# Graph attention stack: two inputs' transposes by VectorE blocks and DMA instead of TensorE

**Profile.** One profiled execution on the slowest core, in us unless ns is written; L12 is line 12 of the kernel. 1 busy time (PEld: TensorE's weight loads), 2 busy tenths in 40 slices (PEclk: granted clock), 3 DMA queues, 4 the chain that ended last, 5 costly groups with the idle time before them and its releaser, 6 DMA issues.

```text
span 535.2 us, 15990 instructions; the slowest of 8 cores (532.6 to 535.2 us)
## 1 busy us (share of the span) xinstructions
PE 521.1 (97%) x5160; PEld 483.8 (90%) x5160; DVE 465.7 (87%) x1268; ACT 476.2 (89%) x1765; POOL 298.4 (56%) x482
## 2 busy tenths in 40 slices
PE   8999999999999999999999999999999999999993
PEld 8989989999999999999999999999999999998772
DVE  3576898989989999989999899898989889899986
ACT  4666899998899999999998999998899799999893
POOL 0035637574565576665655655667565528577652
PEclk9999999999999999999999999999999999999997
DMA  7985012220211210102101010001100111000001
GB/s 194 229 255 135 2 33 76 76 61 3 61 47 31 59 33 21 34 29 61 32 31 32 18 31 18 32 32 32 31 18 16 33 32 33 16 19 15 19 32 61
DMA packets 19266, 27.06 MB, mean 51 GB/s; under 512 B 3504, under 2 KB 18736, under 8 KB 19184
## 3 DMA queue, kind: packets, MB, share of 16 engines
q1 hardware_dynamic: 19184, 26.03, 17.4%
HBM read 19.44 MB, written 6.29 MB: 48 GB/s over the span
## 4 chain that ended last, share of the span: by engine, by line
PE 86%; DMA 5%; ACT 5%; issue 1%; DVE 1%; SPq 1%; POOL 1%; POOLq 0%; ACTq 0%; DVEq 0%
PE W L601 12%; PE W L602 12%; PE W L603 12%; PE W L764 7%; PE W L592 5%; PE W L594 5%; PE W L593 5%; PE S L682 5%; PE W L778 4%; PE W L703 4%; PE W L754 4%; PE S L689 4%; DMA xT<-in_xT 3%; ACT L L909 2%; PE W L721 2%; PE W L788 2%
## 5 line engine op out<-in xcount | busy, mean ns | idle before, releaser
L909 ACT ACTIVATE L<-W,mG 128x128 f32<-128x128 f32 x384 | 141.3, 418 | 2.7 <-DVE mG L1089 2.1
L1185 POOL TENSOR_TENSOR pT<-pT,rT 128x384 f32<-128x384 f32 x64 | 53.6, 855 | 99.6 <-DVE rT L1007 99.5
L909 ACT ACTIVATION_READ_ACCUMULATOR L<-W,mG 128x1 f32 x384 | 98.0, 259 | 0.0
L1080 DVE COPY_PREDICATED_SCALAR W<-nota,masked 128x512 f32 x96 | 70.9, 744 | 11.0 <-ACT W L898 10.5
L1201 POOL TENSOR_TENSOR hw<-th,rows 128x768 f32<-128x768 f32 x32 | 59.1, 1845 | 37.7 <-ACT th L893 37.0
L860 ACT ACTIVATE pT<-S,mT 128x128 f32<-128x128 f32 x192 | 69.5, 404 | 1.0 <-DVE mT L1000 0.8
L1089 DVE TENSOR_REDUCE mG<-W 128x4 f32<-128x512 f32 x96 | 65.1, 681 | 1.1
L917 ACT ACTIVATE ptG<-W 128x512 f32<-128x512 f32 x96 | 59.6, 638 | 5.5 <-PE W L764 5.2
L898 ACT ACTIVATE W<-W 128x512 f32<-128x512 f32 x96 | 57.2, 619 | 1.1 <-PE W L754 0.8
L764 PE MATMUL W<-ident,L 128*128 128x128 f32 x384 | 57.1, 274 | 0.8 <-ACT L L909 0.5
L1000 DVE CUSTOM_DVE_ANT_0 S<-S,nota 128x128 f32<-128x128 f32 x192 | 49.9, 316 | 1.7 <-PE S L682 1.6
(11 more groups left out here) (167 smaller groups left out, 1877.7 us busy)
## 6 DMA issues: line engine op xcount, KB each, us to landing
x<-in_x SPq DMA_DIRECT2D x16, 192.0 KB, 3.5
mid<-tail SPq DMA_DIRECT2D x16, 192.0 KB, 2.4
x<-mid SPq DMA_DIRECT2D x16, 192.0 KB, 2.6
out<-tail SPq DMA_DIRECT2D x16, 192.0 KB, 2.0
xT<-in_xT SPq DMA_DIRECT2D x13, 192.0 KB, 3.5
ws<-in_L_gnn_Wq SPq DMA_DIRECT2D x6, 192.0 KB, 5.6
ws<-in_L_gnn_Wk SPq DMA_DIRECT2D x6, 192.0 KB, 6.2
ws<-in_L_gnn_Wv SPq DMA_DIRECT2D x6, 192.0 KB, 7.0
```

The costliest lines, as they stand in the source:

```text
L909: done = av(L[:, v % NL, a, :], bank[f"logits{t}", v][:, i * 128:(i + 1) * 128], ACT.Exp, bias=mG[:, v % NG, a:a + 1], accum_out=lG[:, v % ...
L1080: vec.copy_predicated(four(bank[f"logits{t}", v][:, :]), nota[:, v % GRAPHS, :].unsqueeze(1).to_broadcast([128, GB, 128]), masked[:, :].un ...
```

**Timings so far.**

| | before |
|---|---|
| time, median of 3 | 536.73 us (536.7 to 537.36) |
| profiled execution | 537.1 us, span 535.2 us |
| PE busy | 521.1 us (97%) |
| ACT busy | 476.2 us (89%) |
| DVE busy | 465.7 us (87%) |
| POOL busy | 298.4 us (56%) |
| chain that ended last | PE 86%, DMA 5%, ACT 5% |
| DMA | 27.06 MB, mean 51 GB/s |

**Task.**

```python
x = layernorm(x + mha(x, adj, L0))     # 6 heads of 64: softmax over masked scores
x = layernorm(x + gat(x, adj, L1))     # 12 heads of 32, tanh terms, gate
x = layernorm(x + mha(x, adj, L2))
x = layernorm(x + gat(x, adj, L3))     # x: (128 graphs, 128 nodes, 384), float32

# mha: q, k, v = x@Wq+bq, x@Wk+bk, x@Wv+bv; softmax(q k^T / 8 + mask) v @ Wf + bf
# gat: h = x@W; th = tanh(h); attn[i,j] = leaky(th.w_src[i] + th.w_dst[j]), masked softmax
#      o = elu(attn h + b); gate = sigmoid(x @ H_w.T + H_b); gate*o + (1-gate)*x
```

**Change tried.**

- y of units 4 to 28: VectorE transposes each 32x32 block of y into `yb`; a DMA stores `yb` to DRAM and a second one loads it with the blocks in their places, 384 bytes at a time, into `yT`. ScalarE makes the high part from it and GpSimd, no longer VectorE, the low part. Units 0 to 3 and 29 to 31 stay with TensorE, which transposes a copy of y with its columns in the new order (a second write of the norm).
- x of units 16 to 31: in the same way from the tail of units 0 to 15 (`x_blocks`, `turn_x`, `load_x_T`). The low parts of x from unit 4 on are GpSimd's.
- The features land in another order over the partitions, so the rows of six weights are reordered on the host.
- Weights lie by blocks of 128 output columns, so that the first projections wait for a block of columns, not for the whole weight. Two staging buffers in place of three.
- All five orders of steps are new. The order of TensorE has 16 x_T and 25 y_T steps fewer, and 23 `warm` steps in place of 56.

```diff
-WSLOTS, NSTAGE, BANKS = 8, 3, 6
+WSLOTS, NSTAGE, BANKS = 8, 2, 6
+SOON, LATE, EARLY = 4, UNITS - 3, 4
...
+        y_turns = lambda v: SOON <= v < LATE
+        y_by_PE = lambda v: v + 1 - (LATE - SOON if v >= LATE else 0)
+        y_low = lambda v: (g_yTl, v - SOON + 1) if y_turns(v) else (d_yTl, y_by_PE(v))
+        yb_read = lambda v: (s_yb, 16 * (v - SOON + 1)) if y_turns(v) else (p_yT, y_by_PE(v))
+        x_low = lambda v: (d_xTl, v + 1) if v < EARLY else (g_xTl, v - EARLY + 1)
+        x_turned, y_turned = turned
+        blocks_T = lambda ap: ap.rearrange("(q r) (b n) -> (r b) q n", q=4, b=4)
+        by_q = lambda ap: ap.rearrange("p (q n) -> p q n", q=4)
+        by_t = lambda ap: ap.rearrange("p (q t c) -> p t q c", q=4, t=KT)
+        nodes = lambda ap: ap.rearrange("p t (q c) -> p t q c", q=4)
...
             def load_x_T(v):
...
                 if v >= NXT:
-                    sp.wait_ge(d_xTl, v - (NXS if v >= NTAIL + NXS else NXT) + 1)
-                dma(x_T_tile(v), I["xT"][v]).then_inc(s_xT[v % NXT], 16)
+                    sp.wait_ge(*x_low(v - (NXS if v >= NTAIL + NXS else NXT)))
+                if half(v):
+                    sp.wait_ge(s_xb, 16 * (v - GRAPHS + 1))
+                    dma(by_q(xT[:, (v - NTAIL) % NXS, :]), blocks_T(x_turned[v - GRAPHS])).then_inc(s_xT[v % NXT], 16)
+                else:
+                    dma(x_T_tile(v), I["xT"][v]).then_inc(s_xT[v % NXT], 16)
+
+            def turn_x(v):
+                sp.wait_ge(d_xb, v + 1)
+                dma(x_turned[v], xb[:, :]).then_inc(s_xb, 16)
+
+            def turn_y(v):
+                sp.wait_ge(d_yb, v + 1)
+                dma(y_turned[v], yb[:, :]).then_inc(s_yb, 16)
+
+            def load_y_T(v):
+                sp.wait_ge(s_yb, 16 * (v - SOON + 1))
+                if v > SOON:
+                    sp.wait_ge(g_yTl, v - SOON)
+                dma(by_q(yT[:, :]), blocks_T(y_turned[v])).then_inc(s_yT, 16)
...
-            def x_T(v):
-                if v == GRAPHS:
-                    pe.wait_ge(s_ident, 16)
-                pe.wait_ge(s_x[v % NX], 16 * (v // NX + 1))
-                if ("x_T", v) in freed:
-                    pe.wait_ge(*freed["x_T", v])
-                ps = bank["x_T", v]
-                for t in range(KT):
-                    done = tr(ps[:, t * 128:(t + 1) * 128], x[:, v % NX, t * 128:(t + 1) * 128], ident[:, :])
-                done.then_inc(p_xT, 1)
-
             def q_T_01(v):
-                pe.wait_ge(d_xTl, v + 1)
-                if v % GRAPHS < 2:
-                    weights_in(6 * half(v) + 1)
+                pe.wait_ge(*x_low(v))
                 if ("q_T_01", v) in freed:
                     pe.wait_ge(*freed["q_T_01", v])
                 ps = bank["q_T_01", v]
                 for f in range(2):
+                    if v % GRAPHS < 2:
+                        pe.wait_ge(d_wl[f], 6 * half(v) + 1)
                     done = pair_T(ps[:, f * 256:(f + 1) * 256], Wq, v, f)
                 done.then_inc(p_q01, 2)
...
             def y_T_high(v):
-                act.wait_ge(p_yT, v + 1)
                 if v >= NYT:
                     act.wait_ge(p_h, v - NYT + 1)
                     act.wait_ge(p_g, v - NYT + 1)
-                av(yTh[:, v % NYT, :, :], t3(bank["y_T", v]), ACT.Copy).then_inc(a_yTh, 1)
+                if y_turns(v):
+                    act.wait_ge(s_yT, 16 * (v - SOON + 1))
+                    av(nodes(yTh[:, v % NYT, :, :]), by_t(yT[:, :]), ACT.Copy).then_inc(a_yTh, 1)
+                else:
+                    act.wait_ge(p_yT, y_by_PE(v))
+                    av(yTh[:, v % NYT, :, :], t3(bank["y_T", v]), ACT.Copy).then_inc(a_yTh, 1)
...
+            def y_blocks(v):
+                dve.wait_ge(d_y, v + 1)
+                dve.wait_ge(*yb_read(v - 1))
+                vec.transpose(yb[:, :], y[:, v % NY, :]).then_inc(d_yb, 1)
...
+            def x_blocks(v):
+                dve.wait_ge(d_res, v + 1)
+                if v > 0:
+                    dve.wait_ge(s_xb, 16 * v)
+                vec.transpose(xb[:, :], tail[:, v % NTAIL, :]).then_inc(d_xb, 1)
...
+            def x_T_low(v):
+                pool.wait_ge(a_xTh, v + 1)
+                s = v % NXT
+                if half(v):
+                    g.tensor_tensor(nodes(xTl[:, :, s, :]), by_t(xT[:, (v - NTAIL) % NXS, :]), nodes(xTh[:, :, s, :]), ALU.subtract).then_inc(g_xTl, 1)
+                else:
+                    g.tensor_tensor(xTl[:, :, s, :], x_T_tile(v), xTh[:, :, s, :], ALU.subtract).then_inc(g_xTl, 1)
+
+            def y_T_low(v):
+                pool.wait_ge(a_yTh, v + 1)
+                g.tensor_tensor(nodes(yTl[:, v % NYT, :, :]), by_t(yT[:, :]), nodes(yTh[:, v % NYT, :, :]), ALU.subtract).then_inc(g_yTl, 1)
...
         if a.shape == (D, D):
-            a = a.reshape(KT, 128, D).transpose(1, 0, 2)
+            if name.endswith(("gnn_W", "H_w")) or name in ("L2_gnn_Wq", "L2_gnn_Wk", "L2_gnn_Wv"):
+                a = a.reshape(4, KT, 32, D).transpose(1, 2, 0, 3)
+            a = a.reshape(KT, 128, KT, 128).transpose(1, 2, 0, 3)
```

More of the change, by code:

```diff
@@ L30 @@
[L30 to L34, removed]
@@ new lines @@
+gat_probs_T1@9:5 src_dst@10:4 context@12:3 gat_probs_T2@9:1 v_proj@14:4 logits0@10:1 logits2@10:2 logits1@10:3
+k_T_01@15:5 out_proj@12:4 h_proj@11:0 probs_T0@13 gat_probs_T2@10:2 probs_T1@13 gate_proj@11:5 v_proj@15:2
+gat_probs_T0@10:0 scores@14 weighted_T@9:1 context@13:3 src_dst@11:1 o_back@9:0 gat_probs_T1@10:4 v_proj@16:2
+out_proj@13:3 logits1@11:5 probs_T0@14 logits2@11:0 weighted_T@10:1 logits0@11:4 probs_T1@14 h_proj@12:2
+gate_proj@12:1 scores@15 context@14:5 gat_probs_T1@11:3 q_T_01@17:1 src_dst@12:0 gat_probs_T2@11:2 o_back@10:4
@@ new lines @@
+v_proj@25:2 gat_probs_T1@20:5 probs_T1@24 logits2@21:4 gat_probs_T2@20:3 logits0@21:5 probs_T0@24 out_proj@23:1
+weighted_T@20:3 scores@25 logits1@21:4 gat_probs_T2@21:3 v_proj@26:0 h_proj@22:3 context@24:2 gat_probs_T0@21:1
+q_T_01@27:0 gate_proj@22:1 src_dst@22:5 o_back@20:4 qk_T_2@27:3 gat_probs_T1@21:1 logits2@22:5 logits0@22:2
+logits1@22:4 probs_T0@25 probs_T1@25 out_proj@24:0 k_T_01@27:3 h_proj@23:1 scores@26 context@25:0 weighted_T@21:3
+gat_probs_T2@22:4 gate_proj@23:5 v_proj@27:2 o_back@21:3 src_dst@23:4 gat_probs_T0@22:0 gat_probs_T1@22:1
@@ new lines @@
+out_proj@25:5 probs_T1@26 logits1@23:2 logits2@23:3 probs_T0@26 v_proj@28:4 context@26:0 weighted_T@22:1 scores@27
+logits0@23:4 h_proj@24:2 q_T_01@29:5 gate_proj@24:1 out_proj@26:2 gat_probs_T2@23:3 o_back@22:1 gat_probs_T0@23:4
+src_dst@24:5 gat_probs_T1@23:0 qk_T_2@29:3 h_proj@25:5 logits2@24:4 logits0@24:0 logits1@24:3 probs_T0@27
+weighted_T@23:1 probs_T1@27 k_T_01@29:5 gat_probs_T2@24:1 context@27:2 scores@28 src_dst@25:4 o_back@23:5
+gate_proj@25:1 v_proj@29:4 gat_probs_T0@24:0 logits2@25:1 out_proj@27:2 probs_T1@28 logits1@25:4 logits0@25:5
@@ new lines @@
+gat_probs_T1@24:0 probs_T0@28 h_proj@26:3 scores@29 context@28:0 weighted_T@24:1 gat_probs_T2@25:2 gate_proj@26:3
+v_proj@30:1 o_back@24:5 src_dst@26:4 gat_probs_T1@25:2 k_T_01@31:3 gat_probs_T0@25:2 logits2@26:0 probs_T1@29
+logits1@26:4 logits0@26:3 probs_T0@29 qk_T_2@31:5 h_proj@27:2 out_proj@28:1 q_T_01@31:0 context@29:3 weighted_T@25:5
+scores@30 src_dst@27:1 gat_probs_T0@26:0 gate_proj@27:2 o_back@25:4 gat_probs_T1@26:5 logits0@27:3 logits2@27:0
+gat_probs_T2@26:2 out_proj@29:1 logits1@27:5 probs_T1@30 probs_T0@30 v_proj@31:4 scores@31 context@30:2
@@ new lines @@
+elu_exp@8 weight_high1@8 context_high@12 gat_probs_T_out1@9 gat_probs_T_out2@9 att_exp0@13 y_T_high@11 leaky2@10
+att_exp1@13 leaky1@10 k_out_01@15 leaky0@10 gat_exp4@10 gat_exp5@10 gate_tanh@10 h_tanh@11 weight_high2@9
+gat_probs_T_out2@10 gat_exp0@10 probs_T_out0@13 probs_T_out1@13 gat_exp1@10 gat_exp2@10 weight_high1@9
+gat_probs_T_out0@10 gat_exp3@10 weight_high0@9 weighted_T_out@9 att_exp0@14 context_high@13 att_exp1@14 elu_exp@9
+weight_high0@10 gat_probs_T_out1@10 gate_tanh@11 y_T_high@12 leaky1@11 leaky2@11 leaky0@11 probs_T_out0@14
@@ new lines @@
+weighted_T_out@10 gat_exp2@11 h_tanh@12 probs_T_out1@14 gat_exp3@11 x_T_high@18 gat_exp0@11 weight_high1@10
+gat_exp4@11 gat_exp5@11 context_high@14 gat_exp1@11 gat_probs_T_out1@11 gate_tanh@12 x_T_high@19 att_exp1@15
+gat_probs_T_out2@11 att_exp0@15 elu_exp@10 leaky2@12 q_out_01@17 y_T_high@13 leaky1@12 k_out_01@17 gat_exp4@12
+gat_exp5@12 leaky0@12 h_tanh@13 gat_probs_T_out0@11 probs_T_out1@15 probs_T_out0@15 gat_exp2@12 qk_out_2@17
+gat_exp0@12 weight_high2@10 gat_exp1@12 gat_exp3@12 weighted_T_out@11 att_exp0@16 context_high@15 att_exp1@16
@@ new lines @@
+gat_probs_T_out1@12 elu_exp@11 gat_probs_T_out0@12 y_T_high@14 x_T_high@20 weight_high1@11 weight_high0@11 leaky0@13
+leaky2@13 gat_probs_T_out2@12 probs_T_out0@16 probs_T_out1@16 h_tanh@14 gat_exp0@13 gat_exp4@13 gat_exp1@13
+gat_exp5@13 weighted_T_out@12 leaky1@13 weight_high2@11 gate_tanh@13 att_exp0@17 gat_probs_T_out0@13 att_exp1@17
```

(102 more changed lines are left out.)

645 lines of the change are left out of this document (288 added, 357 removed).

**Forecast.** TensorE was taken to bound 60 to 490 us, with ScalarE next at 407 us, so at most 23 us gained; two thirds, 15 us, plus 1 us at the start gave 536.7 - 16 = 521 us, range 510 to 537.

**Effect.** The edit cost 0.6% of the run time.

The changed kernel takes 540.39 us (median of 4, 539.38 to 541.06) against 536.72 us before; the ratio is 1.006, with a 95% interval of 1.0037 to 1.0084. It is slower, by about 3.2 us by the ratio, where 16 us less were forecast, and the time lies outside the stated range.

A forecast was written before the change was run, and what follows sets the result against it.

The forecast's parts named there:

- 75 and 48 transposes at 275 and 274 ns are 33.8 us: Transposes of y and x taken off TensorE: 20.6 + 13.2 = 33.8 us less, leaving its 430 us stretch about 396 us.
- TensorE sets the pace, with ScalarE 26 us behind it: Between 60 and 490 us TensorE, busy 429.7 of 430 us, was taken as the limit; ScalarE was busy 403.9 us.
- The two thirds of 23 us: Share of the at most 23 us gain (430 - 407, ScalarE becoming the limit) expected as shorter time: 15 us.
- VectorE ends slightly lower: VectorE loses 53 subtractions (about 31 us), gains 41 block transposes (19 us at 465 ns) and seven second norms (5 us).
- 1 us gained at the start: At the start, first matmuls wait for only a third of a weight's columns: 1 us saved.
- ScalarE's copies from SBUF at 582 ns: ScalarE's 41 high-part copies read SBUF at 582 ns against 508 and 503 from PSUM: 3 us more, 407 us needed.
- GpSimd's 53 subtractions at about 1.0 us: Low-part subtractions moved to GpSimd: 53 us more, some 66% busy, not a limit by itself.
- Late landings could cost 1 us for each tile, 544 us: Strongest slower case: late 384-byte DMAs stall in-order engines about 1 us per each of 41 tiles; slower given 0.14.

**Why the prediction was wrong.**

The forecast was 521 us, from 34 us less of TensorE's work of which half would become time. Measured was a ratio of 1.006, some 3 us slower. The main cause has two parts. First, in this kernel an engine's freed time is mostly not time: TensorE's transposes were worth 13.4 us of its time, and the orders turned about a fifth of such relief into a shorter run (1.9 us of 10.5, the interval allows 0.6 to 3.2), so some 2 us were to be had. Second, the new start loses more than that: in the traces ScalarE has done its first 70 us of work 5.4 us later than before, while the rest of the kernel takes 2.8 us less. By the runs, the old start put back gave 2.5 us, and the added work taken away, mostly VectorE's, 2.4 us.

- **75 and 48 transposes at 275 and 274 ns are 33.8 us.** Wrong by 2.5 times. 275 ns is how long one is drawn, from its start to its modelled end. Its neighbours overlap it: three of y began at 188.26 us and the next matmul at 188.59. The distance of starts is 109 ns, which makes 13.4 us for 123. The group's own busy time said part of it: 96 of them in 15.9 us is 166 ns each, not 275. By the Trainium skill, "TensorE: Matmul & The Clock Gate", Part 2, step 5 (NX overlap), the next matmul streams in while the one before it drains. The trace agrees: 0.49 us for three, where one is drawn 0.27 us.
- **TensorE sets the pace, with ScalarE 26 us behind it.** The step that failed. With two of three such transposes left out in the old orders and no other work changed, 10.5 us less of TensorE gave a ratio of 0.9964, 1.9 us. With 9.4 us less of ScalarE in the old orders the ratio was 1.0006. Neither of the two alone set the pace, though TensorE was drawn busy 99.9% of the middle; VectorE was not relieved in the old orders. By an estimate from the starts of matmuls, TensorE's waits grew from 68 to 75 us when its work was cut, and to 81 us in the change. That fixed orders over several engines hand a wait from one to the next fits this, but no run shows it by itself. The two thirds of 23 us had no measurement behind them.
- **VectorE ends slightly lower.** It ended 4.0 us higher (469.7 against 465.7). A block transpose took 569 and 562 ns, not 465, the norms written a second time 6.9 us, not 5, and the norm of the tail grew by 3.7 us in all, which the sum did not have. With all added work cut away (VectorE down to 455.8 us) the ratio was 1.0016 in place of 1.006, so the added work costs some 2.4 us, mostly VectorE's as far as the runs tell.
- **1 us gained at the start.** The wrong sign. By 100 us ScalarE was 5.3 us of work behind the kernel before. With the old order of the steps of the first 66 us put into the changed kernel (with it a third staging buffer for the weights, and four subtractions back on VectorE) the ratio was 1.0014, 2.5 us less than the change. The third staging buffer alone gave 1.0049, no difference that could be told. What the start loses is paid at the end unless the middle gains it back: with ScalarE's work cut in the old orders, the one core whose ScalarE had waited 5.7 us for a landed input at 36 us took 539.6 us, the other seven 533.2 to 534.6.
- **ScalarE's copies from SBUF at 582 ns, GpSimd's 53 subtractions at about 1.0 us.** Right: 582 and 580 ns, and 1024 ns. That the length of GpSimd's work is no limit was right too: with its subtractions cut to 266 ns the ratio stayed at 1.0066.
- **Late landings could cost 1 us for each tile, 544 us.** It did not happen. The stores landed after 1.9 us and the loads after 2.7 us, ScalarE waited 1.7 us in all, and without any wait for them the ratio was 1.0068. The time ended on the other side by a way that the prediction did not name.

The parts add up roughly, if they are taken as independent, which was not tried: TensorE's relief -2.4 us (1.9 scaled from 10.5 to 13.4), the start +2.5, the added work +2.4, together +2.5 of the 3.2 us measured; the rest lies within the intervals. Which step of the start's order loses the time stays open: the one wait that stands out, 2.8 to 4.8 us of ScalarE at 43 to 47 us for a load of the input that was issued behind a weight's, became shorter with the third staging buffer, and the time stayed. Why ScalarE is 2.6 us slower between 450 and 490 us stays open too. Beside the mean of the cores their spread grew: spans of 532.8 to 539.2 us after, 532.6 to 535.2 before, and the slowest one is the metric.

**What to carry to other kernels.**

Take what an instruction costs a pipelined engine from the distance of starts in a timeline, not from its mean duration; the mean times the count came out 2.5 times too high here. An engine that is drawn busy 97 to 100% can still be following the others: cut some of the suspected work in the unchanged orders (2% of TensorE's was enough here), and see what the time does, before work is moved off it. When the orders of all engines are made anew, compare the first 100 us and the last 100 us by themselves, since a start that falls behind needs a faster middle to be made good.

**What the hardware showed that was not expected.**

The clock of TensorE fell in the start. On the slowest core after, TensorE waited 1.97 us for GpSimd's division, and in the window after that the granted clock was 0.57 on average. The timeline around the wait, and the windows (the granted clock is the third number from the end):

```profile
25.97 0.28 PE L637 MATMUL W<-xTh,w1l 128*128 128x256 f32 x1
28.22 1.54 PE L723 MATMUL S<-ident,pT 128*128 128x128 f32 x6 [1.97 <-POOL pT L1248]
29.41 0.56 PE L635 MATMUL W<-xTh,w0h 128*128 128x256 f32 x1
29.77 0.41 PE L636 MATMUL W<-xTl,w0h 128*128 128x256 f32 x1
```

```profile
24.00:28.00 4.00, 2.26 (x18) 2.05 (x18) 1.39 (x10) 2.41 (x9) 1.85 (x2) 1.00 0.97 310
28.00:32.00 4.00, 3.78 (x19) 3.78 (x20) 0.00 (x0) 2.21 (x6) 1.39 (x3) 0.57 0.76 247
32.00:36.00 4.00, 4.00 (x56) 3.55 (x55) 2.34 (x11) 3.49 (x11) 0.77 (x1) 1.00 0.13 29
```

It was at the lower of its two levels, 1.2 GHz, for 3.4 us at 28 to 33 us, on three of the eight cores after and on none before, and matmuls of 256 columns are drawn 0.41 us long there and 0.28 us just before. Their spans were 539.0, 537.8 and 539.2 us, but a core without it took 539.0 us too, so no price of it is shown. With ScalarE's work cut in the old orders one core had such a stretch too, from 39.1 us, and took 539.6 us against 533.2 to 534.6 of the others; but its ScalarE had waited 5.7 us for a landed input before that, so its lateness came first.

GpSimd can hold VectorE up. In the change the norm of the tail took 470 ns in the median and up to 1957 ns, each long one while an instruction of GpSimd ran. A timeline of the change:

```profile
480.35 1.83 POOL L1264 TENSOR_TENSOR hw<-th,rows 128x768 f32<-128x768 f32 x1 [0.68 <-ACT th L930]
...
480.44 1.96 DVE L1199 TENSOR_SCALAR tail<-tail,mv,rs 128x384 f32<-128x384 f32 x1
```

It ends about 0.2 us after GpSimd's, as the other long ones do. Six of 32 were over 600 ns, on each of the eight cores, and none before on any; the group's mean rose from 465 to 581 ns, 3.7 us in all. The Trainium skill, "GPSIMD Engine Reference", section 1, says that GpSimd shares its SBUF interfaces with VectorE, with contention for VectorE's instructions in a two-port performance mode or with two SBUF inputs. The trace agrees that such pairs collide, 1957 ns in place of 470; it does not show in which mode the norm ran.
